# A fused decoder layer: new order of the instruction streams around the second tile's maximum scores

## What was changed

Only the order of calls changes, on all four engines. On TensorE, the four max_scores of the second self tile go ahead of the attend calls beside which they stood, and their transpose ahead of the last attend; the projection of the second tile's cross queries goes from behind the transposed maxima of the first tile to between its fourth and fifth max_scores; the eight max_scores of the second cross tile begin beside the third attend, where they stood behind the fifth, and their transpose stands before the last two attend calls. VectorE's list follows: the rotation of those queries stands between the maxima of the first cross tile. On ScalarE, the second tile's rot_high, rows_high and spread_q stand ahead of the first probs of the cross attention.

```diff
--- before.py
+++ after.py
@@ -562,8 +562,8 @@
         pool.wait_ge(S.new, NT * NP)
         fw.split_low(pool, nc.gpsimd, "wu", 0)
         fw.split_low(pool, nc.gpsimd, "wu", 1)
+        by_cos(3)
         out_bias(C, 1)
-        by_cos(3)
         pool.wait_ge(C.spread[1], NT * len(C.spreads(1)))
         fw.split_low(pool, nc.gpsimd, "wd0")
         fw.split_low(pool, nc.gpsimd, "wd1")
@@ -741,24 +741,24 @@
         plain(2)
         attn_high(S, 1, 0)
         place_v(1)
-        attn_high(S, 1, 1)
+        fw.split_high(act, "wu", 0)
         rot_high(2)
         rows_high(0)
+        attn_high(S, 1, 1)
         spread_q(C, 0)
-        fw.split_high(act, "wu", 0)
         fw.split_high(act, "wu", 1)
         input_high(S, 1)
         fw.split_high(act, "wd0")
         fw.split_high(act, "wd1")
         plain(3)
+        rot_high(3)
+        rows_high(1)
+        spread_q(C, 1)
         probs(C, 0, 0)
         probs(C, 0, 1)
         probs(C, 0, 2)
-        rot_high(3)
-        rows_high(1)
         probs(C, 0, 3)
         probs(C, 0, 4)
-        spread_q(C, 1)
         probs(C, 0, 5)
         probs(C, 0, 6)
         attn_high(C, 0, 0)
@@ -994,14 +994,14 @@
         low(1, 1, 1)
         spread_q(S, 1)
         maxima(S, 1, 0)
+        maxima(S, 1, 1)
+        maxima(S, 1, 2)
         normalise(S, 0, 0)
-        maxima(S, 1, 1)
+        maxima(S, 1, 3)
+        shifts(S, 1)
         attn_low(S, 0, 0)
         normalise(S, 0, 1)
-        maxima(S, 1, 2)
-        maxima(S, 1, 3)
         add_residual(S, 0, 0)
-        shifts(S, 1)
         statistics(S, 0, 0)
         attn_low(S, 0, 1)
         swapped(0)
@@ -1013,24 +1013,24 @@
         normed(S, 0, 1)
         rot_low(0)
         input_low(S, 0)
+        normalise(S, 1, 0)
         swapped(1)
         by_sin(1)
+        normalise(S, 1, 1)
         rotated(1)
-        normalise(S, 1, 0)
-        normalise(S, 1, 1)
+        attn_low(S, 1, 0)
         rot_low(1)
         swapped(2)
-        attn_low(S, 1, 0)
         by_sin(2)
+        rotated(2)
         add_residual(S, 1, 0)
-        rotated(2)
-        statistics(S, 1, 0)
-        attn_low(S, 1, 1)
         rot_low(2)
         rows_dve(0)
+        attn_low(S, 1, 1)
         third_copy(dve, nc.vector, C, 0, 0)
         spread_q(C, 0)
         add_residual(S, 1, 1)
+        statistics(S, 1, 0)
         statistics(S, 1, 1)
         maxima(C, 0, 0)
         normed(S, 1, 0)
@@ -1039,31 +1039,31 @@
         input_low(S, 1)
         maxima(C, 0, 2)
         maxima(C, 0, 3)
+        swapped(3)
         maxima(C, 0, 4)
+        by_sin(3)
         maxima(C, 0, 5)
+        rotated(3)
         maxima(C, 0, 6)
         maxima(C, 0, 7)
+        rot_low(3)
         shifts(C, 0)
-        swapped(3)
-        by_sin(3)
-        rotated(3)
-        rot_low(3)
         rows_dve(1)
         third_copy(dve, nc.vector, C, 1, 0)
         spread_q(C, 1)
         maxima(C, 1, 0)
-        normalise(C, 0, 0)
         maxima(C, 1, 1)
         maxima(C, 1, 2)
         maxima(C, 1, 3)
-        attn_low(C, 0, 0)
         maxima(C, 1, 4)
+        normalise(C, 0, 0)
         maxima(C, 1, 5)
-        add_residual(C, 0, 0)
         maxima(C, 1, 6)
         maxima(C, 1, 7)
+        attn_low(C, 0, 0)
+        shifts(C, 1)
+        add_residual(C, 0, 0)
         normalise(C, 0, 1)
-        shifts(C, 1)
         statistics(C, 0, 0)
         attn_low(C, 0, 1)
         normed(C, 0, 0)
@@ -1350,23 +1350,23 @@
         project_v_raw(1)
         scores(S, 0, 0)
         scores(S, 0, 1)
+        max_scores(S, 1, 0)
+        max_scores(S, 1, 1)
         attend(S, 0, 0)
         attend(S, 0, 1)
-        max_scores(S, 1, 0)
-        max_scores(S, 1, 1)
         scores(S, 0, 2)
         scores(S, 0, 3)
+        max_scores(S, 1, 2)
+        max_scores(S, 1, 3)
         transpose_attn(S, 0, 0)
         attend(S, 0, 2)
+        transpose_maxima(S, 1)
         attend(S, 0, 3)
-        max_scores(S, 1, 2)
-        max_scores(S, 1, 3)
         project_out(S, 0, 0)
         project(0, 1)
-        transpose_maxima(S, 1)
         transpose_attn(S, 0, 1)
+        project(1, 1)
         project_v(0)
-        project(1, 1)
         project_out(S, 0, 1)
         project_v(1)
         scores(S, 1, 0)
@@ -1388,40 +1388,40 @@
         transpose_input(S, 1)
         max_scores(C, 0, 2)
         max_scores(C, 0, 3)
+        project(1, 0)
         max_scores(C, 0, 4)
         max_scores(C, 0, 5)
         max_scores(C, 0, 6)
         max_scores(C, 0, 7)
         transpose_maxima(C, 0)
-        project(1, 0)
         scores(C, 0, 0)
         scores(C, 0, 1)
         attend(C, 0, 0)
         scores(C, 0, 2)
         attend(C, 0, 1)
         scores(C, 0, 3)
+        max_scores(C, 1, 0)
+        max_scores(C, 1, 1)
         attend(C, 0, 2)
         scores(C, 0, 4)
+        max_scores(C, 1, 2)
         attend(C, 0, 3)
+        max_scores(C, 1, 3)
         scores(C, 0, 5)
+        max_scores(C, 1, 4)
         attend(C, 0, 4)
+        max_scores(C, 1, 5)
         scores(C, 0, 6)
-        max_scores(C, 1, 0)
-        max_scores(C, 1, 1)
+        max_scores(C, 1, 6)
+        transpose_attn(C, 0, 0)
+        max_scores(C, 1, 7)
         attend(C, 0, 5)
-        max_scores(C, 1, 2)
-        transpose_attn(C, 0, 0)
-        max_scores(C, 1, 3)
+        transpose_maxima(C, 1)
         scores(C, 0, 7)
-        max_scores(C, 1, 4)
+        project_out(C, 0, 0)
         attend(C, 0, 6)
-        max_scores(C, 1, 5)
-        project_out(C, 0, 0)
-        max_scores(C, 1, 6)
         attend(C, 0, 7)
-        max_scores(C, 1, 7)
         transpose_attn(C, 0, 1)
-        transpose_maxima(C, 1)
         scores(C, 1, 0)
         scores(C, 1, 1)
         project_out(C, 0, 1)
```

## What the kernel has to compute

```python
x = _layernorm(x + _L0_attn_ref(x, Wq, bq, Wk, bk, Wv, bv, Wo, bo))      # 16 heads, causal, ALiBi
x = _layernorm(x + _L0_xattn_ref(x, ctx, pos, pos, Wq, Wkv, Wout, bout)) # 32 heads, axial rope on q and k
x = _layernorm(x + _L0_ffn_ref(x, w_gate, w_up, w_down))                 # silu(gate) * up, then down
# x: (64 sequences, 64 tokens, 256), ctx: (64, 64, 128), hidden 1024
```

## Baseline

| | before |
|---|---|
| median of 3 runs | 167.5 us (167.08 to 167.53) |
| the profiled execution | 167.25 us, span of its slowest core 165.7 us |
| spans of the eight cores | 161.2 to 165.7 us |
| PE busy | 125.2 us (76%) |
| DVE busy | 95.9 us (58%) |
| ACT busy | 66.6 us (40%) |
| POOL busy | 56.3 us (34%) |
| chain that ended last | PE 56%, DVE 19%, issue 12%, ACT 6%, DMA 3% |

### Profiler output for the unedited kernel

The page is one execution under the profiler, slowest core; times in us unless marked ns, Lnnn a source line. Parts: engine busy times, 40 slices in busy tenths (PEclk is TensorE's granted clock), DMA queues, the critical chain, the costliest instruction groups (busy, mean ns, idle before and its releaser), DMA issues.

```text
span 165.7 us, 3649 instructions; the slowest of 8 cores (161.2 to 165.7 us)
## 1 busy us (share of the span) xinstructions
PE 125.2 (76%) x1207; PEld 103.8 (63%) x1212; DVE 95.9 (58%) x205; ACT 66.6 (40%) x108; POOL 56.3 (34%) x64
## 2 busy tenths in 40 slices
PE   1999997959788915324598549629899999999950
PEld 1677763555676803324488337518699999999950
DVE  0419968904557785886806777642435673457652
ACT  2178795161634761394115652005532321243100
POOL 6147206070695850108703065010112331343411
PEclk9999997556999985555555985855999999999996
DMA  3994500891000129500000000000000000000101
GB/s 121 178 328 151 127 4 4 225 344 67 6 2 4 47 47 303 169 4 0 4 4 0 4 2 4 2 4 4 0 4 0 0 4 0 0 0 6 63 0 65
DMA packets 4449, 9.54 MB, mean 58 GB/s; under 512 B 1138, under 2 KB 2290, under 8 KB 4163
## 3 DMA queue, kind: packets, MB, share of 16 engines
q1 hardware_dynamic: 4208, 9.13, 18.5%
q10 hardware_dynamic: 191, 0.18, 0.6%
q0 software_dynamic: 32, 0.01, 0.0%
HBM read 8.18 MB, written 1.08 MB: 56 GB/s over the span
## 4 chain that ended last, share of the span: by engine, by line
PE 56%; DVE 19%; issue 12%; ACT 6%; DMA 3%; DVEq 1%; POOLq 0%; POOL 0%; ACTq 0%; SPq 0%
PE max_scores L1119 5%; PE chain L1119 4%; PE max_scores L1120 4%; PE pv L1252 4%; PE max_scores L1121 4%; PE chain L1121 3%; PE chain L1120 3%; DVE maxima L862 3%; PE chain L1136 3%; PE max_scores L1203 3%; PE scores L1147 2%; DVE q L854 2%; PE scores L1233 2%; PE chain L1126 2%; ACT probs L651 2%
## 5 line engine op out<-in xcount | busy, mean ns | idle before, releaser
L520 POOL TENSOR_TENSOR rstd<-rstd,minus_half 128x1 f32<-128x1 f32 x12 | 6.8, 564 | 44.5 <-DVE rstd L917 44.5
L862 DVE TENSOR_REDUCE maxima<-max_scores 128x8 f32<-128x512 f32 x23 | 15.3, 687 | 10.1 <-PE max_scores L1203 9.9
L651 ACT ACTIVATE probs<-scores 128x512 f32<-128x512 f32 x24 | 13.6, 592 | 15.2 <-PE scores L1233 14.9
L1252 PE MATMUL pv<-values,probs 128*64 128x64 f32 x384 | 17.7, 250 | 2.5 <-ACT probs L651 2.5
L1252 PEld LDWEIGHTS pv<-values,probs 128*64 128x64 f32 x384 | 15.9, 161 | 4.6 <-issue 4.1
L1203 PE MATMUL max_scores<-x_k,q 96*128 96x64 f16 x128 | 8.5, 231 | 9.3 <-DVE q L854 7.4
L526 POOL TENSOR_TENSOR attn_w_then_hidden<-s_k,attn_w_then_hidden 128x512 fp32r<-128x512 f32 x7 | 9.0, 1291 | 15.3 <-ACT attn_w_then_hidden L692 15.3
L1203 PEld LDWEIGHTS max_scores<-x_k,q 96*128 96x128 f16 x128 | 6.9, 122 | 11.5 <-issue 10.9
L1233 PE MATMUL scores<-q,x_k 97*64 97x256 f16 x64 | 8.2, 362 | 3.1 <-DMA q<-maxima_t 2.8
L692 ACT ACTIVATE attn_w_then_hidden<-s_k 128x512 fp32r<-128x512 f32 x8 | 5.0, 631 | 13.0 <-DVE s_k L950 13.0
L903 DVE TENSOR_TENSOR stream<-chain,stream 128x256 f32<-128x256 f32 x11 | 4.5, 421 | 9.8 <-PE chain L1121 9.8
(11 more groups left out here) (186 smaller groups left out, 382.7 us busy)
## 6 DMA issues: line engine op xcount, KB each, us to landing
probs<-in_late_w SPq DMA_DIRECT2D x2, 512.0 KB, 6.7
q<-in_f_wg SPq DMA_DIRECT2D x1, 1024.0 KB, 8.0
q<-in_f_wu SPq DMA_DIRECT2D x1, 1024.0 KB, 10.7
s_k<-in_f_wd SPq DMA_DIRECT2D x2, 512.0 KB, 7.2
x_k<-in_x_T SPq DMA_DIRECT2D x2, 256.0 KB, 5.2
stream<-in_x_tok SPq DMA_DIRECT2D x1, 512.0 KB, 9.2
cos_sin<-cos_sin_table SPq DMA_DIRECT2D x1, 512.0 KB, 4.8
k_split_parts<-k SPq DMA_DIRECT2D x4, 128.0 KB
```

What stands on the lines that cost most here:

```text
L520: nc.gpsimd.tensor_tensor(rstd[:, t, pr:pr + 1], rstd[:, t, pr:pr + 1], minus_half[:], ALU.pow).then_inc(L.rstd, 1)
L651: nc.scalar.activation(PT[pr][:, bass.ts(x, 512)], psX[k % 2][:], ACT.Exp).then_inc(L.exp, 1)
L862: nc.vector.tensor_reduce(mx[t][:, bass.ts(m, 8)], max_banks(L, t)[m % len(max_banks(L, t))][:].rearrange("p (c k) -> p c k", k=SEQ), AX_X ...
L1252: last = nc.tensor.matmul(psO[pr][(h % 2) * SEQ:(h % 2 + 1) * SEQ, col:col + VW], PT[pr][:, bass.ts(h, SEQ)], vb(L, t)[:, pr, h * L.VS:h * ...
```

## On the chip

The kernel now needs 3.3% more time.

The changed kernel took 172.59 us (median of 4, 171.31 to 173.0) against 167.42 us (167.08 to 167.53): ratio 1.033, 95% interval 1.0252 to 1.0408. The forecast was 165.0 us, faster. So the time moved by 5.2 us the other way.

A forecast was written before the change was run, and what follows sets the result against it. Between 35 and 112 us lists waiting for one another bound it, no engine full. Second-tile scores at 92.8 + 0.6 + 14.2 = 107.6 us, 3.8 earlier, less 1.3 given back: 167.5 - 2.5 = 165.0 us, range 162.6 to 168.2.

The forecast's parts named there:

- The self attention: Two max_scores fill the 0.63 us in which TensorE waited for probs; most was off the path, 0.6 us taken.
- spread of the second queries: VectorE's way to the second cross tile's spread queries ends 3.3 + 0.6 = 3.9 us earlier, near 92.8 us.
- The cross attention: Early projection ends the spread earlier; the second tile's scores start 3.8 us earlier, 1.3 us given back, 2.5 us remain.
- VectorE's wait for the plain copy: In the cross attention, the early projection takes away VectorE's 3.31 us of waiting.
- the 1.3 us given back: Deduction of 1.3 us for bank waits between probs, scores and maxima and for VectorE's normalising afterwards.
- The stretch from the first exponential to those scores: From probs near 92.8 us, 0.6 + 14.2 us of TensorE's work lead to the second tile's scores at 107.6 us.
- The wait for the shift row: The second maxima's transpose comes before the last products, so the 2.81 us wait is covered.
- The granted clock: TensorE's remaining work up to the second tile's scores runs at a granted clock similar to before.
- the way to the slower side: TensorE idles from about 82 to 93 us, then works at 0.5; scores at 113.5 us, about 169.5 us; slower 0.22.
- the far case: The low clock of 0.5 after TensorE's idling: 14.2 us become about 20, time about 169.5 us; slower 0.22.

The follow-up runs named there:

- first executions: Earlier executions of the unchanged kernel after, whose timed median was 172.59 us; in two of them the slowest core stood at a mean clock of 0.776.
- second profile: The kernel after, unchanged, profiled once more for a trace with only clock levels 0.5 and 1.0: 170.35 us, slowest core 168.8 us.

## Review

### Why the prediction was wrong

**Main cause.** The loss comes from the order of VectorE and ScalarE for the second self tile (its normalising, the second key rotation, the first query rotation, its statistics). With only this undone, the changed kernel took 164.03 us, ratio 0.9807 (0.9731 to 0.9883), against 172.59 us with it. It moves later work by 1.7 us directly, and the granted clock makes several us more of that. How much more depends on the order of the cross attention behind it: the same order cost 3.0 us with the old cross order (170.07 against 167.09 us) and 8.6 us with the new one. So the self attention's part of the change, 2.9 us more by itself, and the cross attention's part, 2.9 us less by itself, gave 5.2 us more together.

**The self attention (forecast: 0.6 us earlier). This step failed, in its sign.** It counted the two max_scores that fill a 0.63 us wait and looked no further down VectorE's list. The max_scores themselves were harmless: they and what belongs to them, alone, gave 167.09 us, ratio 1.000 (0.9972 to 1.0029). What cost stood 25 us later. Timeline before, and then after, on cores whose clock had nearly the same course up to here (before core 1, after core 5):

```profile
58.45 0.63 ACT L609 ACTIVATE k<-rot 128x512 f16<-128x512 f32 x1 [2.04 <-DVE rot L826]
59.80 0.68 DVE L831 TENSOR_TENSOR k<-rot,k 128x512 f16<-128x512 f32 x1
60.66 0.74 DVE L812 STREAM_SHUFFLE rot<-rot 128x512 f32<-128x512 f32 x1
...
73.82 0.69 DVE L862 TENSOR_REDUCE maxima<-max_scores 128x8 f32<-128x512 f32 x1
```

```profile
60.15 0.63 ACT L609 ACTIVATE k<-rot 128x512 f16<-128x512 f32 x1 [3.31 <-DVE rot L826]
61.78 0.42 DVE L891 TENSOR_TENSOR attn_t_lo<-chain,attn_t_hi 128x256 fp32r<-128x256 f32 x1 [1.72 <-ACT attn_t_hi L658]
62.12 1.30 DVE L831 TENSOR_TENSOR k<-rot,k 128x512 f16<-128x512 f32 x1
63.61 0.72 DVE L812 STREAM_SHUFFLE rot<-rot 128x512 f32<-128x512 f32 x1
...
73.82 0.41 DVE L907 BATCH_NORM_STATS2 stats<-stream 128x6 f32<-128x256 f32 x1
74.83 0.43 DVE L907 BATCH_NORM_STATS2 stats<-stream 128x6 f32<-128x256 f32 x1
...
75.92 0.69 DVE L862 TENSOR_REDUCE maxima<-max_scores 128x8 f32<-128x512 f32 x1
```

attn_low now stands ahead of the key's low part and waits 1.72 us for ScalarE, so the shuffle of the first cross queries starts at 63.61 us for 60.66. Much of this is made good later, not all: from the transposed self input to the first cross max_scores it is 19.7 us (54.31 to 74.05) for 18.9 us (53.99 to 72.90 with the cross half alone). Then two statistics, not one, stand ahead of the first maxima: from max_scores to the transposed maxima it is 15.6 us (74.05 to 89.68) for 14.8 us (72.67 to 87.46 with this order undone). Together 1.7 us, read from the timelines; neither call was tried fully by itself. With the self attention's part of the change alone it is nearly the same on a matched core: the transposed maxima at 83.62 us for 82.02. So VectorE's and ScalarE's spread of the second queries, forecast 3.9 us earlier (0.6 from here, 3.3 from the cross attention), started 1.1 us earlier on the slowest cores (93.48 for 94.62).

**The cross attention (forecast: second tile's scores 3.8 us earlier, 1.3 given back). Right in kind and near in size, in part by luck.** With the cross attention's part of the change alone, the self attention as before, the kernel took 164.42 us, ratio 0.9828 (0.9787 to 0.987), 2.9 us less; forecast for the whole change were 2.5. The rest is read with the second self tile's order undone, on a core matched to one of the kernel before. The spread of the second queries, forecast 3.3 us earlier by this part, started 2.8 us earlier (91.26 for 94.03), though VectorE's wait for the plain copy did not go away (2.88 us for 3.31, at another place). The scores of the second cross tile start at 108.66 us for 110.72, 2.1 us earlier and not 3.8, and the first feed-forward matmul at 118.26 for 121.0, 2.7 us earlier: the 1.3 us given back did not come, and the two misses nearly cancel. The stretch from the first exponential to those scores took 15.5 us, forecast 14.8, but at a granted clock of 0.85, where the forecast had about 0.7. From 96 to 112 us the clock was 0.94 on the slowest core of that kernel and 0.68 on that of the kernel before. The forecast did not count on that, so it is luck that its sum came out near. The wait for the shift row is covered, as forecast.

**The granted clock (forecast: like before, 0.69 to 0.75). This step failed.** The sum had 14.8 us from the first exponential to the second tile's scores, 14.2 of them busy. On the slowest core it was 19.3 us, 17.3 busy, at a granted clock of 0.57. The low clock was named as the way to the slower side, with the scores at 113.5 us and a time of 169.5; they started at 114.67 us on the slowest core of an execution of 170.35 us, and the median was 172.6. The trace shows how small a shift decides it. Measured from the fall of the clock to 0.5 ahead of the cross attention, at 60.9 us in the kernel after (core 5) and 60.4 us with the second self tile undone (core 0):

| | fall of the clock | first cross product | clock back at 1.0 | second tile's scores | span |
|---|---|---|---|---|---|
| second self tile undone | 60.4 | 93.84 (33.4 later) | 97.9 | 108.66 | 162.4 us |
| changed kernel | 60.9 | 96.07 (35.2 later) | 112.1 | 114.67 | 168.8 us |

(The undone kernel also had 1.0 from 80.8 to 84.2 us, and so had the two cores of the changed kernel with the shortest spans, at about that time.) The cross order is the same in both; from the fall on, the product comes 1.8 us later, the clock 13.7 us (51.2 for 37.5). From the transposed maxima on, 3.8 of the 6.0 us between the two at the second scores are made: 89.68 to 114.67 is 25.0 us, 87.46 to 108.66 is 21.2. From there on both need the same (38.1 us from the first feed-forward matmul to TensorE's last). In the changed kernel's profiled execution the clock is back 4.0 us after the first product on one core and 16.5 us after it on another, with spans of 162.5 and 168.2 us; with the order undone it is 3.9 to 4.5 us on all eight. A kernel whose slowest of eight cores counts is timed by the worst of these.

The profiles of all kernels with this cross order and no added work (the cross attention's part alone, the second self tile undone, the changed kernel twice, one statistics call moved) show a step. Of 38 cores with two clock levels, 20 began the first cross product 30.0 to 33.9 us after that fall, and their clock was back 34.1 to 37.6 us after it; 18 began it after 34.6 to 35.5 us, and their clock was back after 40.9 to 51.2 us. All cores of the kernels without the new second self tile order are among the 20. This is no rule for other orders: with ScalarE's spread moved behind three probs the product came 31.2 to 33.8 us after the fall and the clock 47.8 to 61.4 us after it.

That the clock, and not only the waits, is at work was tried: 18 matmuls without a use in TensorE's waits ahead of the first cross product brought 172.6 down to 170.0 us, the mean of the cores' spans from 166.7 to 163.3 us, and seven of the eight cores of the profiled execution to spans of 159.6 to 163.6 us; the eighth, whose clock fell back, had 167.2.

The Trainium skill, page "TensorE: Matmul & The Clock Gate", section "What's actually happening", says that the activity monitor's window is free-running and does not start with the kernel, so that the transition point varies, by half a microsecond either way. The trace agrees that it varies, and by far more: on the eight cores of one execution the distance between the same product and the rise is 4.0 to 16.5 us.

**What stays open.** What makes the step between 33.9 and 34.6 us, and so why 1.8 us are enough, was not settled: the work from 74 to 96 us is nearly the same in both kernels (9.36 and 9.98 us of TensorE). How much of the loss the rotation and the statistics each make was not settled either; one call of statistics moved ahead of the queries' low part brought 170.0 us but moved the transposed maxima by only 0.2 us. And two of the first executions had slowest cores at a mean clock of 0.776, lower than any core in the second profile (0.802), so the last 2 us are seen in the clock and not in a timeline.

**The range.** 162.6 to 168.2 us held the time of the cross attention's part and of the change with its second self tile undone, not that of the whole. No term of the sum could come out as a loss ahead of the cross attention, and the clock's price was named only as the far case.

### What to carry to other kernels

Follow a reordering through every engine's list to the first place where the critical path waits for it: here VectorE's calls put ahead of the second key rotation and of the first cross maxima cost more than the calls that the change is named after. Where a reordering gathers TensorE's waits into one light stretch ahead of a dense one, price the dense one at both clock levels and on all cores, since the slowest sets the time. When a change has several parts, time them apart before it is thrown away: of these, one was worth 3 us, one nothing, and one cost 3 us by itself and 8.6 us beside the first. Their prices did not add up.

### What the runs showed of the hardware

TensorE at 11.00 of 11 us busy stayed at a granted clock of 0.50 (slowest core after, 97 to 108 us); on that core it rose 16.0 us after the stretch's first product. Equal programs on the eight cores of one execution ended 6.3 us apart (162.5 to 168.8 us), in the order of their clock from 96 to 112 us. And more work made most cores faster: with 18 matmuls added, the mean of 48 core spans was 163.3 us, without them 166.7 us.
